# Second attention: the query bias as one of the 512 weight columns instead of a bias row added to the scores

## What was changed

The rows of the normalised x sum to zero, so one constant taken off all weights of a row changes nothing: each query weight loses the first column of its own row, which leaves the first column zero. The bias takes its place, and the first column of normalised x is set to ones. The weights of a head come with the bias as column 513; GpSimd subtracts the first column from the other 511 and copies the bias into the first, ahead of the split. The bias products, their copies, stores and loads, and the matmuls with ones for the scores go.

```diff
@@ -76,7 +76,8 @@
         cT_lo = sb("cT_lo", [P, DT, B * S2], F32R)
         arena = sb("arena", [P, 26112], F32R)
         prob = sb("prob", [P, RING, L + 2 * S2])
-        wq_raw = sb("wq_raw", [P, 2, DT * HD])
+        wq_wide = sb("wq_wide", [P, 2, D + 16])
+        wq_raw = wq_wide[:, :, 0:D]
         wo_raw = sb("wo_raw", [P, 2, D])
         kv_val = sb("kv_val", [P, 2, 512])
         ident = sb("ident", [P, P])
...
@@ -144,7 +143,6 @@
         Qf = Q.rearrange("p z j t -> p z (j t)")
         kvw = PTf.rearrange("p z (r c) -> p z r c", r=3)
         stage = Qf.rearrange("p z (r c) -> p z r c", r=4)
-        kbst = O.rearrange("p z r c -> p (z r c)")[:, 0:4 * B * S2].rearrange("p (r z c) -> p r z c", r=2, z=2)
         ds_bc = bb_bc
         bias_raw = bb_bc[0:2, :]
         bias_hl = arena[0:2, 24064:26112].rearrange("p (z c) -> p z c", z=2)[:, :, 0:D]
...
@@ -317,7 +313,7 @@
 
                 self.k_in = [sem(f"a1_k_in{j}") for j in range(2)]
                 self.v_in = [sem(f"a1_v_in{j}") for j in range(2)]
-                self.kb_in = [sem(f"a1_kb_in{b}") for b in range(B)]
+                self.wq_less = sem("a1_wq_less")
 
         a0, a1 = AttentionSems(0), FoldedSems()
         f0_in, f0_hi, f0_split = sem("f0_in"), sem("f0_hi"), sem("f0_split")
...
@@ -538,13 +528,6 @@
                         for r in range(4):
                             sp.wait_ge(kv_stored[r], stored(blocks_through(5), r))
                     load_v(0, 0, n // 3 - 10)
-                g = bias_group(n)
-                if g is not None:
-                    sp.wait_ge(kb_split, g + 1)
-                    for z in range(2):
-                        sp.dma_start(kbscr[g, :, z].rearrange("b h k -> h b k"),
-                                     kbst[0:GH, g % 2, z].bitcast(F32).rearrange("h (b k) -> h b k", b=B)
-                                     ).then_inc(kb_stored[g % 2], 16)
 
             for r in range(4):
                 sp.wait_ge(kv_stored[r], stored(N0, r))
...
@@ -581,7 +564,7 @@
                     g = 2 * i + k // B
                     if not known or t < STEPS1:
                         wait(sp, a.wq_split[k % 2], 4 * i + k // 2)
-                        sp.dma_start(wq_raw[:, k % 2, :], wq1T[t]).then_inc(a.wq_in[k % 2], 16)
+                        sp.dma_start(wq_wide[:, k % 2, 0:D + 1], wq1T[t]).then_inc(a.wq_in[k % 2], 16)
                         if k % B == 0:
 
                             if not known or g >= 2:
...
@@ -606,21 +589,12 @@
                             sp.dma_start(V1[:, z, par, :, 0:2 * S2].bitcast(F32),
                                          src.rearrange("p m c k -> p m (c k)")).then_inc(a.v_in[par], 16)
                             sp.dma_start(V1[:, z, par, :, 2 * S2:3 * S2].bitcast(F32), src[:, :, 0, :]).then_inc(a.v_in[par], 16)
-                    if not known or B <= t < B + STEPS1:
-
-                        b = k % B
-                        wait(sp, a.scores, 2 * t - 14)
-                        sp.dma_start(kb[0:2, b, :].bitcast(F32),
-                                     kbscr[g - 1, b].rearrange("z h k -> z (h k)")).then_inc(a.kb_in[b], 16)
-
 
                 sp.wait_ge(a0.wq_split[0], PAIRS)
                 sp.wait_ge(a0.wq_split[1], PAIRS)
                 sp.wait_ge(a0.wo_added, 2 * STEPS)
                 for n in range(4):
                     sp.wait_ge(kv_stored[n], stored(len(kv_blocks), n))
-                for n in range(2):
-                    sp.wait_ge(kb_stored[n], 16 * KV1)
                 for t in range(UNROLL):
                     step(0, t)
                 with sp.Fori(1, STEPS1 // UNROLL) as i:
...
@@ -768,6 +742,14 @@
                         pool.wait_ge(a.wq_in[j], 16 * (m + 1))
                         wait(pool, a.kw, 2 * t - 2)
                         settled(pool)
+                        pool.tensor_scalar(wq_raw[:, j, 1:D], wq_raw[:, j, 1:D], wq_raw[:, j, 0:1], 1.0, ALU.subtract,
+                                           ALU.mult).then_inc(a.wq_less, 1)
+                        pool.wait_ge(a.wq_less, 2 * t + 1)
+                        settled(pool)
+                        pool.tensor_scalar(wq_raw[:, j, 0:1], wq_wide[:, j, D:D + 1], 1.0, 1.0, ALU.mult,
+                                           ALU.mult).then_inc(a.wq_less, 1)
+                        pool.wait_ge(a.wq_less, 2 * t + 2)
+                        settled(pool)
                         pool.tensor_scalar(wqT[:, 0, j, :], wq_raw[:, j, :], 1.0, 1.0, ALU.mult,
                                            ALU.mult).then_inc(a.wq_hi[j], 1)
                         pool.wait_ge(a.wq_hi[j], m + 1)
...
@@ -786,6 +768,9 @@
                 pool.wait_ge(a0.q, STEPS)
                 for t in range(UNROLL):
                     step(0, t)
+                    if t == 1:
+                        pool.wait_ge(ln_T_done, 2 * NT)
+                        pool.memset(xn[:, :, 0:1], 1.0).then_inc(xn_ones, 1)
                 with pool.Fori(1, STEPS1 // UNROLL) as i:
                     for k in range(UNROLL):
                         step(i, k)
...
@@ -1265,7 +1248,8 @@
                 for tt in range(TPB * b, TPB * b + TPB):
                     if tt >= 4:
                         dve.wait_ge(ln_T_done, NT * q + tt - 3)
-                    dve.tensor_scalar(xn[:, tt % 4, :], xres[:, tt, :], mv[:, tt, 0:1], rstd[:, tt:tt + 1],
+                    d0 = 1 if q == 2 else 0
+                    dve.tensor_scalar(xn[:, tt % 4, d0:D], xres[:, tt, d0:D], mv[:, tt, 0:1], rstd[:, tt:tt + 1],
                                       ALU.subtract, ALU.mult).then_inc(ln_xn, 1)
 
             def ln_lo(q, b):
...
@@ -1284,9 +1268,6 @@
                     ln_apply(0, 1)
                 if n == 2:
                     ln_lo(0, 0)
-                if n == 3:
-                    dve.wait_ge(bq_hi, 1)
-                    dve.tensor_tensor(bqs[:, 1, :], bq_sb[:], bqs[:, 0, :], ALU.subtract).then_inc(bq_split, 1)
                 if n == 4:
                     ln_lo(0, 1)
                     ln_stats(0, 2)
...
@@ -1299,16 +1280,6 @@
                 for c in range(4, 12):
                     if split_after[c] == n:
                         split_chunk(c)
-                g = bias_group(n)
-                if g is not None:
-
-                    src, hi, lo = psS[g % 2][0:GH, 0:B * S2], kbst[0:GH, g % 2, 0, :], kbst[0:GH, g % 2, 1, :]
-                    dve.wait_ge(kb_sum, g + 1)
-                    if g >= 2:
-                        dve.wait_ge(kb_stored[g % 2], 32 * (g // 2))
-                    dve.tensor_copy(hi, src).then_inc(kb_hi, 1)
-                    dve.wait_ge(kb_hi, g + 1)
-                    dve.tensor_tensor(lo, src, hi, ALU.subtract).then_inc(kb_split, 1)
 
             def attention():
                 a, nkt, keys = a0, KT, KEYS
...
@@ -1730,6 +1701,8 @@
 
                 for tt in range(TPB * b, TPB * b + TPB):
                     pe.wait_ge(ln_xn, NT * q + tt + 1)
+                    if q == 2:
+                        pe.wait_ge(xn_ones, 1)
                     if ln_before(q, tt):
                         pe.wait_ge(ln_lo_done, NT * q + ln_before(q, tt))
                     for d in range(DT):
...
@@ -1754,16 +1727,6 @@
                 kv_block(n)
                 if n in (6, 7):
                     ln_T(0, n - 4)
-                g = bias_group(n)
-                if g is not None:
-
-                    pe.wait_ge(kv_split, n - 2)
-                    if g == 0:
-                        pe.wait_ge(bq_split, 1)
-                    if g >= 2:
-                        pe.wait_ge(kb_split, g - 1)
-                    product(psS[g % 2][0:GH, 0:B * S2], hl(bqs, slice(GH * g, GH * g + GH)),
-                            hl(stage, (n - 3) % 4, slice(0, B * S2)), True, True).then_inc(kb_sum, 1)
 
             def attention():
                 a, nkt, keys = a0, KT, KEYS
...
@@ -1948,11 +1911,9 @@
                             dst = psS[u][:, 0:GH * S2]
                             grid = dst.rearrange("p (h k) -> p h k", h=GH)
                             for d in range(DT):
-                                product(grid, pair(xnT_hi, xnT_lo, d, slice(q0, q0 + P)),
-                                        [kw_of(z, d, k) for z in range(2)], d == 0, False)
-                            if u == 0:
-                                pe.wait_ge(a.kb_in[b], 16 * g)
-                            pe.matmul(dst, ones_r[:], kb[:, b, :], start=False, stop=True).then_inc(a.scores, 1)
+                                last = product(grid, pair(xnT_hi, xnT_lo, d, slice(q0, q0 + P)),
+                                               [kw_of(z, d, k) for z in range(2)], d == 0, d == DT - 1)
+                            last.then_inc(a.scores, 1)
                     if live(s - 1):
 
                         pe.wait_ge(a.norm, 2 * s)
...
@@ -2173,7 +2134,7 @@
         "wbT": rows(g["L0_ffn_W_base"].T, D)[0], "bb": t(g["L0_ffn_b_base"]),
```

(20 more changed lines are left out.)

## The computation

```python
def _layernorm(x, axis=-1, eps=1e-05):
    m = jnp.mean(x, axis=axis, keepdims=True)
    v = jnp.var(x, axis=axis, keepdims=True)
    return (x - m) / jnp.sqrt(v + eps)
...
def _L1_xattn_ref(query, kv, Wq, bq, Wkv, bkv, Wo, bo):
    HID = 512; NHEAD = 32; NKV = 8; HDIM = 128; G = NHEAD // NKV
    B, L, _ = query.shape
    Lk = kv.shape[1]
    scale = 1.0 / np.sqrt(HDIM)
    q = (query @ Wq + bq).reshape(B, L, NKV, G, HDIM)
    k_, v_ = jnp.split(kv @ Wkv + bkv, 2, axis=-1)
    k = k_.reshape(B, Lk, NKV, HDIM)
    v = v_.reshape(B, Lk, NKV, HDIM)
    scores = jnp.einsum('blkgd,bmkd->bkglm', q, k) * scale
    attn = jax.nn.softmax(scores, axis=-1)
    o = jnp.einsum('bkglm,bmkd->blkgd', attn, v).reshape(B, L, NHEAD * HDIM)
    return o @ Wo + bo
...
    x = x + _L0_xattn_ref(_layernorm(x), ctx_4096, ...)
    x = x + _L0_ffn_ref(_layernorm(x), ...)
    x = x + _L1_xattn_ref(_layernorm(x), ctx_4096, ...)
    x = x + _L1_ffn_ref(_layernorm(x), ...)
```

## The kernel as it stood

| what | value |
| --- | --- |
| median of 3 runs | 1384.97 us (1382.72 to 1387.31) |
| profiled execution, own time | 1384.88 us |
| its span in the profile | 1383.1 us |
| granted TensorE clock, mean | 0.991 |
| TensorE busy | 1332.0 us (96%), 7408 matmuls |
| VectorE busy | 918.6 us (66%) |
| ScalarE busy | 728.3 us (53%) |
| GpSimd busy | 596.3 us (43%) |

### One profiled run, no edit

One profiled execution on the slowest core, in us unless ns is written; L12 is line 12 of the kernel. 1 busy time (PEld: TensorE's weight loads), 2 busy tenths in 40 slices (PEclk: granted clock), 3 DMA queues, 4 the chain that ended last, 5 costly groups with the idle time before them and its releaser, 6 DMA issues. The chain is left out here.

```text
span 1383.1 us, 24932 instructions
## 1 busy us (share of the span) xinstructions
PE 1332.0 (96%) x7408; PEld 1161.4 (84%) x7408; DVE 918.6 (66%) x1931; ACT 728.3 (53%) x1976; POOL 596.3 (43%) x879
## 2 busy tenths in 40 slices
PE   6989999999999999999999898999999998899999
PEld 5988888888888888888888687899999986778887
DVE  6446666666666666666666766777777778676675
ACT  5556544554454455445445325767676674644531
POOL 2114545445544445544444105555555411555442
PEclk9999999999999999999999999999999999999999
DMA  6684100121102100121000202322223110121101
GB/s 210 234 260 145 32 24 24 57 65 30 30 32 70 34 30 30 36 83 32 15 15 1 69 9 80 110 63 71 80 80 95 34 47 31 54 69 46 45 31 61
DMA packets 73869, 88.74 MB, mean 64 GB/s; under 512 B 14738, under 2 KB 45522, under 8 KB 73684
## 3 DMA queue, kind: packets, MB, share of 16 engines
q1 hardware_dynamic: 73812, 88.04, 20.3%
HBM read 71.17 MB, written 16.84 MB: 64 GB/s over the span
## 5 line engine op out<-in xcount | busy, mean ns | idle before, releaser
L1697 PE MATMUL bank<-arena 128*128 128x512 f32 (+2 forms) x1024 | 371.3, 363 | 4.3 <-issue 2.4
L1699 PE MATMUL bank<-arena 128*128 128x512 f32 (+2 forms) x1024 | 365.7, 357 | 0.0
L1698 PE MATMUL bank<-arena 128*128 128x512 f32 (+2 forms) x1024 | 364.8, 356 | 0.0
L1336 DVE TENSOR_REDUCE negmax<-bank 128x1 f32<-128x320 f32 x256 | 125.8, 491 | 215.4 <-PE bank L1699 215.4
L966 ACT ACTIVATE arena<-bank 128x384 fp32r<-128x384 f32 x256 | 126.1, 493 | 239.2 <-PE bank L1809 238.9
L1697 PEld LDWEIGHTS bank<-arena 128*128 128x128 f32 x1024 | 192.9, 188 | 41.1 <-issue 4.3
L1698 PEld LDWEIGHTS bank<-arena 128*128 128x128 f32 x1024 | 193.1, 189 | 34.9
L730 POOL TENSOR_SCALAR prob<-prob,rinv 128x64 f32<-128x64 f32 x256 | 82.2, 321 | 320.6 <-DVE rinv L1367 320.6
L1699 PEld LDWEIGHTS bank<-arena 128*128 128x128 f32 x1024 | 192.7, 188 | 26.2
L1697 PE MATMUL bank<-xnT_hi,arena 128*128 128x512 f32 x392 | 164.9, 421 | 9.7 <-DVE arena L1549 3.5
L1359 DVE TENSOR_TENSOR arena<-bank,arena 128x384 fp32r<-128x384 f32 x256 | 141.0, 551 | 24.0 <-ACT arena L966 23.9
(11 more groups left out here) (204 smaller groups left out, 2618.2 us busy)
## 6 DMA issues: line engine op xcount, KB each, us to landing
wo_raw<-wo SPq DMA_DIRECT2D x24, 512.0 KB, 3.6
wq_raw<-wq SPq DMA_DIRECT2D x32, 256.0 KB, 2.6
wq_raw<-wq1T SPq DMA_DIRECT2D x32, 256.0 KB, 2.6
vscr<-arena SPq DMA_DIRECT2D x24, 256.0 KB, 3.2
arena<-kscr SPq DMA_DIRECT2D x24, 256.0 KB, 3.3
kscr<-arena SPq DMA_DIRECT2D x8, 512.0 KB, 3.0
arena<-vscr SPq DMA_DIRECT2D x16, 256.0 KB, 3.1
kv_val<-wo SPq DMA_DIRECT2D x8, 512.0 KB, 3.5
```

The source lines that it names most:

```text
L1336: dve.tensor_reduce(negmax[:, r, 0:1], psS[u % 2][:, 0:keys], AX, ALU.max, negate=True).then_inc(a.negmax, 1)
L1697: pe.matmul(dst, wT[0], mv_[0], start=first, stop=False)
L1698: pe.matmul(dst, wT[1], mv_[0], start=False, stop=False)
L1699: return pe.matmul(dst, wT[0], mv_[1], start=False, stop=last)
```

## Expected

The prediction took TensorE to bound the second attention, with GpSimd mattering only at its start. Its sum was 1385 - 7.7 (ones matmuls) - 2 (first stage) + 1.5 (GpSimd) = 1376.8 us, given as 1377, range 1372 to 1382.

## Measured

The kernel now needs 0.6% less time.

| what | before | after |
| --- | --- | --- |
| median | 1384.63 us (1381.59 to 1387.31, 8 runs) | 1377.05 us (1373.32 to 1379.09, 8 runs) |
| profiled execution, own time | 1384.88 us | 1377.58 us |
| its span | 1383.1 us | 1375.8 us |
| TensorE busy, matmuls | 1332.0 us, 7408 | 1323.3 us, 7320 |
| GpSimd busy | 596.3 us (43%) | 668.1 us (49%) |

The ratio after to before is 0.994, 95% interval 0.9928 to 0.9951: faster by 7.6 us. That is the predicted time (1377), but two of the terms behind it were too small, with opposite signs, and nearly cancelled, as the rest shows.

A forecast was written before the change was run, and what follows sets the result against it.

The forecast's parts named there:

- The main cause: Second attention: TensorE sets the pace, so dropping 64 ones matmuls at 0.12 us each saves 7.7 us.
- the price of the subtraction on GpSimd: Ahead of each weight split: 511 columns take about 0.7 us, with copy and gaps some 1.1 us a step.
- the term of 1.5 us: Start of second attention: two extra GpSimd instruction pairs delay the first normalisation about 2.2 us, of which 1.5 count.
- the size of what the first stage gives: Key and value stage: 2.9 us of bias matmuls and a 4.00 us wait go; only 2 us counted as gain.
- the rest of GpSimd's time is free: Steady steps of second attention: GpSimd's added some 1.1 us a step falls in idle time and costs nothing.
- The feared case: Second attention: longer GpSimd chain late in all 32 steps, 0.5 us each, 16 us, ending at 1391; slower: chance 0.05.

## Review

### Why the predicted time was right, and what was wrong in its sum

The kernel became faster by 7.6 us, 1384.63 to 1377.05, where 8.2 was predicted. In the traces the matmuls gave 6.6 us, the first stage 4.1, and GpSimd took 3.4 back, where 7.7, 2 and 1.5 were predicted. That the sum met the time is in part luck: two terms were about 2 us too small each, with opposite signs.

**The main cause held: TensorE's matmuls.** The prediction said that TensorE bounds the second attention and that each of the 64 matmuls with ones takes 0.12 us from it, 7.7 us in all. With only those matmuls put back into the changed kernel it took 1385.42 us against 1377.05 without them, and 1384.90 for the kernel before. The steady steps, between the first and the last transposes of the probabilities, took 274.1 us before, 265.3 after and 272.4 with the matmuls back. The other 1.7 us are about the wait of 1.52 us for VectorE that the kernel before had there and the changed one hasn't. The distance of starts was the right price: the records last 0.28 us, and 64 of them would have been 18 us. The Trainium skill ("TensorE: Matmul & The Clock Gate", Part 1) has warm matmuls start N / 2.4 GHz plus about 2.5 ns apart, 109 ns for 256 columns; by that estimate it would have been 7.0 us. The traces have more, 0.12 us: 7.1 us for the 60 of these matmuls in the steady steps.

**Missed: the price of the subtraction on GpSimd.** The prediction took 0.7 us for it, from multiplications by a column, and 1.1 us for both new instructions. It took 2.03 us, and each split took 2.5 us longer (the 2.03, the copy's 0.19 and the gaps). In the start of the stage GpSimd works without a gap through two of these splits until the first normalisation, and TensorE's transposes need that. Predicted was a delay of 2.2 us that costs 1.5. The trace shows 5.6: the work ahead of the stage ended 5.6 us earlier and the first transposes came at 861.6 us, as before. The chain of GpSimd to the first normalisation started 5.1 us earlier and was 5.1 us longer. The traces show this cause from both sides. Without the two instructions that stretch was 4.5 us shorter; with the subtraction cut to one column in two of the 32 steps it was 3.6 us shorter (the kernel's 1374.58 us in six runs is within the scatter of the changed kernel's); with it done twice in those two steps it was 4.2 us longer and the kernel took 1382.94 us, clear of the scatter. At the end of the stage the GpSimd work costs 2.7 us rather than 4.5, since TensorE would wait 1.66 us for VectorE soon after. The mechanism was right; the term of 1.5 us measured 2.7 (3.4 with all that isn't the matmuls). The step that failed is the 0.7 us, taken from rows of another operation: with eight forms side by side all four subtractions of a column took 2.0 to 2.1 us and the two multiplications 0.7.

**Missed: the size of what the first stage gives.** Of the 24 small matmuls (2.9 us) and the wait of 4.00 us for the split of the bias the prediction counted 2 us, a guess, expecting the rest to come back as another wait. With that work put back alone the kernel took 1381.95 us, 4.9 more, and the first attention started at 120.0 us instead of 115.8. That a wait comes back was right: TensorE's waits from 15 to 90 us went from 8.8 us to 7.8 only. For results of ScalarE it waited 3.9 us before and 5.9 after, and a wait of 1.9 us for VectorE is new. What the prediction missed is that the 2.9 us of the matmuls stay: from 35 to 60 us, for one, TensorE was busy for all 25 us in the kernel before. With the 1.0 us of waits they make 3.9 us, near the 4.1 of the trace.

**Held: the rest of GpSimd's time is free.** GpSimd has 53 us more to do in 243 us of steady steps, and TensorE stays busy in all of them. The feared case, that each step is late, would have lengthened this stretch; it shrank by 8.8 us, and the kernel without any of the new instructions has the same 295.3 us from the end of the feed-forward to the last transposes as the one with two subtractions cut: the other 30 cost nothing there.

**Not in the sum: TensorE's clock.** Two stretches with nearly unchanged code, the router with the first feed-forward and all behind the second attention's last transposes, differ by -1.6 and +1.5 us in the two traces. For the first the granted clock in the router's products is the cause that shows: 0.66 before and 1.00 after. With the ones matmuls back it was 0.66 again and the stretch took 66.5 us, as before. The second stretch took 245.8 to 251.3 us in eight traces, seven of them with the same code there. It follows the clock of its first 20 us: 0.91 before, 0.83 after, 1.00 in the shortest and 0.75 in the longest. This is chance, not the change.

By the medians the terms are 8.4 us (matmuls), 4.9 (first stage) and, against them, 1.2 to 2.5 (GpSimd, from the kernels without any of its new instructions and with two cut); they add up to 10.8 to 12.1 us, where 7.6 was measured. In the traces the second attention closes: from the last bias matmul of the feed-forward to the last transposes it is 301.2 us before, 298.0 after and 304.6 with the ones matmuls back, so -6.6 for these and +3.4 for the rest, GpSimd above all. With the first stage's -4.1 that makes -7.3 us, the difference of the two spans; the two stretches that the clock changed by chance cancel (-1.6 and +1.5). That the terms by medians add up to more than the whole is left open. The fastest and the slowest run of one kernel lie 4 to 9 us apart; the start of the first attention alone lies between 112.9 and 115.8 us in six traces with the same code up to there.

### What to carry to other kernels

Price a matmul by the distance to the next start, and count the work of a helper engine as free only in the steady steps: in the first steps of a pipeline it runs without a gap ahead of the engine that sets the pace, and there two instructions of 2 us cost 2.7 us, while the other thirty cost nothing. Take an instruction's duration from a row with the same operation, not only the same engine and shape. A sum that comes out right can hold two errors that cancel; putting the terms back one by one, with a trace of each, shows it.

### What the runs showed of the hardware

- GpSimd, in place on 510 to 512 float32 columns: subtraction of a column 2.01 to 2.11 us, multiplication by a column 0.70 to 0.71, by a constant 0.64, subtraction of a repeated column as a second tensor 1.04. The Trainium skill ("GPSIMD Engine Reference", section 4.1, Engine selection) says that GpSimd's one-input operations are roughly at line rate. At one rate for all of them subtraction and multiplication of a column would take the same time. Here they don't: on 512 columns the one took 2014 ns and the other 701.
- A wait of TensorE can cost more than its length. With the subtraction done twice in two steps, after 2.92 us of idling in an already broken stretch it computed the next 5 us at a granted clock of 0.50 (1.2 instead of 2.4 GHz), and the steps after it took 2.7 us more. With the ones matmuls back a wait of 2.74 us at the same point was followed by a clock of 1.00.
